# Quads 1 to 6: deviations by logarithm and exponential on ScalarE, a Newton step and two more heads on GpSimd

### What is the reference?

```python
def _ln(x, w, b):
    mu = jnp.mean(x, axis=-1, keepdims=True)
    var = jnp.mean(jnp.square(x - mu), axis=-1, keepdims=True)
    return (x - mu) * jax.lax.rsqrt(var + EPS) * w + b
...
q = _ln(q, qln_w, qln_b)
k = _ln(k, kln_w, kln_b)
...
p = jax.nn.softmax(scores, axis=-1)
```

### What was edited?

For quads 1 to 6 the two `pow` instructions are replaced. ScalarE takes the logarithm of the variances and the exponential of minus half of it, placed in its program behind the softmax exponential; GpSimd refines this by one Newton step (four more small instructions behind the guess, one ahead of it). Heads 6 and 7 go from ScalarE to GpSimd, ahead of heads 8 to 11. ScalarE's function tables are loaded by hand: one set at the start, the other in step (1, 3).

```diff
+        def by_logarithm(t, j):
+            return 1 <= 4 * t + j < 7
...
-                    pool.tensor_tensor(rstd[:, b, 0:4], st_a[:, 0:4], minus_half[:, 0:4], ALU.pow).then_inc(rstd_step, 1)
-                    pool.tensor_tensor(rstd[:, b, 4:12], st_a[:, 4:12], minus_half[:, 4:12], ALU.pow).then_inc(rstd_step, 1)
+                    if not by_logarithm(t, j):
+                        pool.tensor_tensor(rstd[:, b, 0:4], st_a[:, 0:4], minus_half[:, 0:4], ALU.pow).then_inc(rstd_step, 1)
+                        pool.tensor_tensor(rstd[:, b, 4:12], st_a[:, 4:12], minus_half[:, 4:12], ALU.pow).then_inc(rstd_step, 1)
+                    else:
+                        pool.tensor_scalar(half_var[:, :], st_a[:, :], -0.5, 0.0, ALU.mult, ALU.add).then_inc(refine_step, 1)
+                        pool.wait_ge(guess_made, by(4, t, j))
+                        pool.tensor_tensor(square[:, :], guess[:, :], guess[:, :], ALU.mult).then_inc(refine_step, 1)
+                        pool.wait_ge(refine_step, by(16, t, 4 * j - 2))
+                        pool.tensor_tensor(square[:, :], square[:, :], half_var[:, :], ALU.mult).then_inc(refine_step, 1)
+                        pool.wait_ge(refine_step, by(16, t, 4 * j - 1))
+                        pool.tensor_scalar(square[:, :], square[:, :], 1.0, 1.5, ALU.mult, ALU.add).then_inc(refine_step, 1)
+                        pool.wait_ge(refine_step, by(16, t, 4 * j))
+                        pool.tensor_tensor(rstd[:, b, :], square[:, :], guess[:, :], ALU.mult).then_inc(rstd_step, 2)
...
+                    if by_logarithm(t, j):
+                        for h in range(6, 8):
+                            last = pool.tensor_scalar(raw[:, b, h, :], raw[:, b, h, :], rstd[:, b, h:h + 1],
+                                                      shift[:, b, h:h + 1], ALU.mult, ALU.add)
+                        last.then_inc(xhat_mid, 1)
                     for h in range(8, 12):
...
+                def deviations():
+                    if has(t, j) and by_logarithm(t, j):
+                        act.wait_ge(rstd_step, by(44, t, 11 * j + 8))
+                        act.activation(ln_var[:, :], st_a[:, :], ACT.Ln).then_inc(ln_made, 1)
+                        act.wait_ge(ln_made, by(4, t, j))
+                        act.activation(guess[:, :], ln_var[:, :], ACT.Exp, scale=-0.5).then_inc(guess_made, 1)
...
+                if (t, j) == (1, 3):
+                    functions(EXP_TANH_SET)
                 if has(t1, j1):
                     act.wait_ge(soft_step, by(16, t1, 4 * j1 + 2))
                     act.wait_ge(p_ready, by(4, t2, j2 + 1))
                     act.activation(ex[:, :, :], shifted[:, :, :], ACT.Exp, scale=SCALE).then_inc(exp_done, 1)
+                deviations()
...
-                    for h in range(4, 8):
+                    for h in range(4, 6 if by_logarithm(t, j) else 8):
```

More of the change, by code:

```diff
@@ L72 @@
 EVICTED_AHEAD = ((0, 1), (0, 2))
+LN_EXP_SET, EXP_TANH_SET = 6, 0
 DEPTH = 4
@@ L146, in bass_xattn_moe @@
         st_a = sb("st_a", [P, 12])
+        ln_var, guess = sb("ln_var", [P, 12]), sb("guess", [P, 12])
+        half_var, square = sb("half_var", [P, 12]), sb("square", [P, 12])
         st_b = sb("st_b", [P, 12])
@@ L238, in bass_xattn_moe @@
         ln1_pow, ln2_pow, rstd_step, p_ready = sem("ln1_pow"), sem("ln2_pow"), sem("rstd_step"), sem("p_ready")
+        ln_made, xhat_mid = sem("ln_made"), sem("xhat_mid")
+        guess_made, refine_step = sem("guess_made"), sem("refine_step")
         x1_kept, act_ready = sem("x1_kept"), sem("act_ready")
@@ L536, in _, with functions @@
         def _(act):
+            def functions(table_set):
+                act.add_instruction(mybir.InstLoadActFuncSet(name=nc.get_next_instruction_name(), ins=[], outs=[],
+                                                             act_func_set_id=table_set))
+            functions(LN_EXP_SET)
             act.wait_ge(const_step, 1)
@@ L1256, in transpose_qk @@
                         pe.wait_ge(cat_scaled, by(8, t3, 2 * j3 + 2))
+                        if by_logarithm(t1, j1):
+                            pe.wait_ge(xhat_mid, by(4, t1, j1))
                     else:
```

### Where does the old version spend its time?

One profiled execution on the slowest core, in us unless ns is written; L12 is line 12 of the kernel. 1 busy time (PEld: TensorE's weight loads), 2 busy tenths in 40 slices (PEclk: granted clock), 3 DMA queues, 4 the chain that ended last, 5 costly groups with the idle time before them and its releaser, 6 DMA issues.

```text
span 275.9 us, 6443 instructions; the slowest of 8 cores (274.8 to 275.9 us)
## 1 busy us (share of the span) xinstructions
PE 251.5 (91%) x2149; PEld 190.0 (69%) x2149; DVE 219.7 (80%) x703; ACT 180.1 (65%) x436; POOL 160.6 (58%) x333
## 2 busy tenths in 40 slices
PE   2998788978889989999999999999999987999996
PEld 1757354644646657778777768688776776999995
DVE  5874859989999899998787999996948696686531
ACT  2557579888697978695847885958629576521410
POOL 6558975579486667837656195919394552223231
PEclk9999999999999999999999999999999999999999
DMA  5999999995000200000000000000000000000000
GB/s 75 175 189 237 231 233 229 233 243 185 2 1 0 62 0 2 2 0 5 0 2 0 21 23 18 1 2 1 2 0 20 2 19 4 2 0 1 21 0 19
DMA packets 6896, 15.63 MB, mean 57 GB/s; under 512 B 1424, under 2 KB 3568, under 8 KB 6736
## 3 DMA queue, kind: packets, MB, share of 16 engines
q1 hardware_dynamic: 4560, 9.99, 12.7%
q0 software_dynamic: 2304, 5.24, 12.1%
HBM read 19.60 MB, written 0.52 MB: 73 GB/s over the span
## 4 chain that ended last, share of the span: by engine, by line
PE 57%; DVE 18%; ACT 10%; POOL 7%; issue 6%; DMA 1%; SPq 0%; ACTq 0%; POOLq 0%; DVEq 0%
PE bank L1344 17%; PE bank L1356 9%; PE bank L1306 6%; PE bank L1264 5%; PE bank L1446 5%; PE bank L1297 5%; DVE stats L885 4%; PE bank L1318 4%; ACT cat L614 3%; ACT raw L750 3%; DVE raw L895 3%; PE bank L1222 3%; PE bank L1494 2%; POOL rstd L496 2%; ACT qkT L555 1%
## 5 line engine op out<-in xcount | busy, mean ns | idle before, releaser
L1344 PE MATMUL bank<-xnT,w_up 128*128 128x128 f32 x448 | 55.0, 277 | 0.0
L1306 PE MATMUL bank<-w_attn,xp 128*128 128x512 f16 x192 | 49.1, 380 | 6.1 <-ACT raw L564 3.2
L1344 PEld LDWEIGHTS bank<-xnT,w_up 128*128 128x128 f32 x448 | 52.2, 192 | 1.1 <-DVE gu L928 0.2
L460 POOL TENSOR_TENSOR act_ff<-gu,combs 128x256 f32<-128x256 f32 x28 | 21.0, 758 | 48.2 <-DVE gu L928 36.5
L885 DVE BATCH_NORM_STATS2 stats<-raw 128x6 f32<-128x128 f32 x192 | 41.0, 277 | 2.7 <-ACT raw L564 2.5
L614 ACT ACTIVATE cat<-bank,inv_smooth 128x128 bf16<-128x128 f32 x128 | 35.7, 382 | 5.7 <-PE bank L1318 5.7
L555 ACT ACTIVATE qkT<-bank,vec,ln_scale 128x512 f32<-128x512 f32 x48 | 37.0, 788 | 0.8 <-PE bank L1264 0.4
L1264 PEld LDWEIGHTS bank<-ident,raw 128*128 128x128 f32 x192 | 22.3, 141 | 18.5 <-DVE raw L895 6.1
L1264 PE MATMUL bank<-ident,raw 128*128 128x128 f32 x192 | 28.6, 277 | 6.0 <-DVE raw L895 2.9
L1306 PEld LDWEIGHTS bank<-w_attn,xp 128*128 128x128 f16 x192 | 16.7, 98 | 24.5 <-ACT raw L564 4.4
L502 POOL TENSOR_SCALAR raw<-raw,rstd,shift 128x128 f32<-128x128 f32 x64 | 32.5, 519 | 1.7
(11 more groups left out here) (138 smaller groups left out, 470.4 us busy)
## 6 DMA issues: line engine op xcount, KB each, us to landing
w_attn<-in_w_blocks POOLq DMA_DIRECT2D x12, 256.0 KB, 10.9
w_kv<-in_kv_blocks SPq DMA_DIRECT2D x4, 512.0 KB, 9.5
w_proj<-in_proj_blocks POOLq DMA_DIRECT2D x4, 512.0 KB, 17.8
w_up<-in_w1T SPq DMA_DIRECT2D x1, 1760.0 KB, 12.7
w_up<-in_w3T SPq DMA_DIRECT2D x1, 1760.0 KB, 24.3
w_down<-in_w SPq DMA_DIRECT2D x1, 1664.0 KB, 32.1
xin<-in_x SPq DMA_DIRECT2D x4, 128.0 KB, 5.5
cin<-in_cond SPq DMA_DIRECT2D x4, 128.0 KB, 5.5
```

The lines of the kernel that those rows point to most:

```text
L1306: last = nc.tensor.matmul(dst, xp[:, ty, part, c, :], w_attn[:, i, c, :], start=(c == 0 and part == 0), stop=(c == KC - 1 and part == 1))
L1344: last = nc.tensor.matmul(dst, w_up[:, w, c, at:at + P], xnT[:, fu % 2, c, :], start=(c == 0), stop=(c == KC - 1))
```

### How long did it take before?

| what | before |
|---|---|
| median of 3 runs (lowest to highest) | 277.55 us (277.23 to 277.99) |
| the profiled execution's own time | 277.58 us |
| its span in the trace, slowest core | 275.9 us |
| granted TensorE clock, all cores | 1.00 |
| busy over the span: PE, DVE, ACT, POOL | 91%, 80%, 65%, 58% |
| busy from 64 to 75 us (11.00 us): PE, DVE, ACT, POOL | 8.92, 10.79, 8.55, 7.07 us |
| busy from 75 to 89 us (14.00 us): PE, DVE, ACT, POOL | 12.43, 12.93, 11.86, 10.71 us |
| busy from 120 to 180 us (60.00 us): PE, DVE | 59.59, 53.14 us |
| L750, ScalarE normalises one head | 64 times, 511 ns |
| L496, GpSimd `pow` of 8 heads | 16 times, 1663 ns |

### What was expected?

VectorE was taken to carry most of the chain of waits in quads 1 to 6, before TensorE becomes the limit. Costs of 6 us, more than half given back, left about 2.3 us more: 279.9 us, range 277.4 to 282.4 us.

### Did it help?

About level: a run takes 0.5% more time than it did.

The changed kernel takes 279.01 us (median of 4 runs, 278.82 to 279.39) against 277.51 us of the kernel before on the same chip: a ratio of 1.005, 95% interval 1.0039 to 1.0062. It is slower by about 1.5 us. The traces' spans are 277.4 us and 275.9 us, so they hold all of it.

What follows compares the result with a forecast made beforehand.

Steps and rivals of the forecast that it cites:

- The main cause: Quad 4, VectorE's key heads: they wait for ScalarE's exponentials, logarithm and the Newton step, rstd at 65.7 us, 1.6 us late.
- The estimate of the new chain: Quad 4, from the softmax exponential's end to rstd: 0.5 us for two small activations, 1.1 us for the Newton step.
- The cost of overlap: VectorE's four heads while GpSimd normalises, 2.29 us against 1.06 us: up to 1 us more in quads 3 to 6, about 3.
- The lateness in quad 5: Quad 5: rstd at about 77.6 us against 76.84 us, moving the split that TensorE waited for; 0.8 us in the sum.
- Quad 1: VectorE's heads in quad 1: a loss of some 0.7 us by lateness.
- Quad 6: Quad 6, like quads 2 and 3: nothing lost by late release of the heads.
- The gain on ScalarE: ScalarE loses two heads of 0.51 us: evictions 0.3 to 0.5 us earlier per quad, quad 3's query heads up to 1 us.
- The other side that the prediction named: Quads paced by ScalarE's evictions and the 8-head pow, VectorE's lateness absorbed: 0.4 us gained per quad, 275.3 us; faster 0.17.
- The table load: ScalarE's function table load in step (1, 3): should hide in ScalarE's wait.
- the large give-back: Waits on VectorE and gains on ScalarE: give back more than half of the 6 us, leaving about 2.3 us more.

### Why was the prediction right, and which of its terms were not?

The forecast was 279.9 us (277.4 to 282.4), slower; measured were 279.01 us, 1.5 us slower than before. A step below runs from the start of one softmax exponential on ScalarE to the start of the next.

**The main cause: right.** The prediction said that the key heads of quad 4 never waited for the whole of the two pow instructions, only for the first (1.01 us), and that behind ScalarE's softmax exponential they would come 1.6 us late. The trace after has them start 2.22 us behind the start of that exponential instead of 0.53 us, with VectorE idle for 1.61 us ahead of exactly these heads, and the step is 1.83 us longer. With quad 4 alone changed the kernel took 279.48 us, 2.0 us more than before; with quad 4 alone put back, 277.89 us; and with only the four key heads of quad 4 given their pow back, everything else changed, 278.02 us. The change as a whole is slower because in quad 4 VectorE, which carries that stretch, needs rstd ahead of the softmax sum, and got it behind ScalarE's exponential, logarithm and exponential and GpSimd's Newton step. The rest of the change is level: quads 1 to 3 gain 1.0 us (1.3 us in their own steps, 0.3 us of it lost again in quad 4's), and quads 5 and 6 lose as much (0.34 and 0.66 us). That it is VectorE's order at j = 0 which makes quad 4 the dear one is read from the traces; no run changed the order, and none put the logarithm ahead of the softmax exponential, though quad 4's variances were there at 61.90 us and that exponential began at 62.23 us.

**The estimate of the new chain: right in its sum.** 0.5 us for the two small activations and 1.1 us for the Newton step were put down. Measured from the end of the exponential to rstd in quad 4: 62.85 to 63.19 us and 63.28 to 64.41 us, 1.56 us together.

**The cost of overlap: this step failed.** The prediction held that VectorE's heads take 2.29 us when GpSimd normalises at the same time and 1.06 us when it does not, and so added about 3 us for quads 3 to 6. Nothing of that came. Before, VectorE's four heads took 2.29, 2.00, 1.06, 1.10, 1.06 and 1.11 us in quads 1 to 6; after, 1.11 or 1.12 us in all six. In the first two it was mostly one head of 1.10 us; in quad 1 it began 0.03 us behind GpSimd's softmax product of 1.04 us and ended 0.09 us behind it, while the heads beside GpSimd's heads took 0.42 to 0.52 us instead of 0.34 us. After the change VectorE starts first, and it is GpSimd's heads that are stretched (two in 1.09 to 1.30 us instead of 0.88 us). The Trainium skill, page "SBUF — State Buffer", section "Who interferes with whom", says of a VectorE instruction in a mode that uses both port pairs that whoever issues first gets the shared pair for the whole instruction and the other fully blocks; the trace agrees, with 1.10 us for an instruction of 0.34 us behind the product. The pairing to look at was which instruction starts first, not whether two groups overlap.

**The lateness in quad 5: right, but less of it reached the step.** 0.8 us were expected; VectorE's heads start 2.24 us behind the exponential instead of 1.50 us, 0.74 us later, and the step is 0.34 us longer. With heads 6 and 7 back on ScalarE it was 0.65 us longer than before, so moving them gave back 0.31 us.

**Quad 1: lateness right, its sign on the end wrong.** VectorE starts 0.78 us later, as forecast (0.7 us), but ends 0.40 us earlier, since none of its heads meets the product any more, and the step is 0.43 us shorter.

**Quad 6: a loss that was not seen.** It was said to lose nothing by lateness; it loses 0.66 us in another way. GpSimd's six heads stand ahead of its softmax product and of the deviation of the second layer normalisation, which ended 0.65 us later behind the exponential, and VectorE waited 0.72 us for it instead of 0.44 us. With heads 6 and 7 back on ScalarE the same step was 0.22 us shorter than before.

**The gain on ScalarE: right in kind, too small.** The prediction had evictions 0.3 to 0.5 us earlier per quad and query heads up to 1 us earlier in quad 3. Counted from the exponential, ScalarE's first eviction behind its heads came 0.73 to 0.89 us earlier in quads 2, 3, 4 and 6, 0.44 us in quad 1 and 0.20 us in quad 5; the shift that releases the query heads ended 0.87 us earlier in quad 3. Quad 3's step is 0.82 us shorter, and with heads 6 and 7 back on ScalarE only 0.06 us. The other side that the prediction named (steps paced by ScalarE's evictions and by the pow of 8 heads) is what quad 3 did; only quads 4 to 6 outweighed it. With quads 1 to 3 alone changed the kernel was 1.0 us faster than before (ratio 0.9964, 0.9939 to 0.9988), so gains there do reach the end, as was argued from TensorE's 59.59 of 60.00 busy us later on.

**The table load: right.** It took 1.28 us from 99.69 us on and was over before VectorE had made the differences that the exponential waits for, with 0.60 us of waiting left. Timeline of ScalarE after:

```profile
99.69 1.28 ACT L564 ACT_TABLE_LOAD   x1
101.58 0.63 ACT L756 ACTIVATE ex<-shifted 128x512 f32<-128x512 f32 x1 [0.60 <-DVE shifted L1165]
```

So the sum came near in part by luck: 6 us of cost with 3.7 us given back was forecast, and 2.8 us of cost with 1.3 us of gain were there. The term of 3 us for overlap and the large give-back set against it were both wrong and cancelled.

### What carries over to other kernels?

A chain that is shorter in busy time can still release its first user later: for each consumer, take the instruction that it really waited for (here the first pow, 1.01 us of 2.7 us), and the other engine's queue in front of the new one. A change that is the same in every pass is not worth the same in each: here it gained 0.8 us in one step and lost 1.8 us in the next, where VectorE normalises ahead of the softmax sum and not behind it, so look at each pass and make the change where it pays. The distance between the starts of one instruction that comes once per step, before and after, finds such a step at once, and its sum is a check on the measured time. It has one trap: where that instruction itself moves against the others of its step, a gain in one distance is in part a loss in the next (0.3 us here).

### What did the runs show of the hardware that was not expected?

- VectorE and GpSimd block each other by order of start. Beside the head of 1.10 us, with the key heads of quad 4 back to pow the clip of 128x1024 took 1.29 us when it began 0.03 us behind GpSimd's product of 1.04 us, against 0.41 us in the same step of the changed kernel. The other way round, in quad 6 after, the clip began 0.04 us ahead of the product and took 0.39 us, while the product took 1.25 us instead of 1.04 us.
- After the change TensorE stood idle for 2.55 us around quad 5's exponential, until VectorE's differences came, and its clock then fell from 2.4 to 1.2 GHz for a while: the granted clock of 75 to 89 us was 0.88, against 1.00 before. Timeline of TensorE after, and a row from the list of busy time by stretch (start to end, width; busy time of PE, PEld, DVE, ACT, POOL; granted clock; DMA share; GB/s):

```profile
76.01 1.86 PE L1536 MATMUL bank<-w_proj,catq 128*128 128x256 bf16 x8 [2.55 <-DVE shifted L1165]
77.67 2.68 PE L1339 MATMUL bank<-w_kv,condT 128*128 128x512 f32 x4
...
75.00:89.00 14.00, 12.46 (x91) 7.54 (x92) 12.45 (x40) 10.97 (x27) 9.03 (x30) 0.88 0.00 1
```

Four matmuls of 128x512 in float32 took 2.68 us instead of 1.88 us there. It did not set the time: cores 2 and 7 had the same idle time (2.55 and 2.54 us), kept a clock of 1.000 and had spans of 277.0 and 276.7 us, within the 276.4 to 277.4 us of the others; quad 5's distance was 11.40 us on all eight cores; and with heads 6 and 7 back on ScalarE all cores were at 0.999 or 1.000 and the kernel was as slow.
- On GpSimd a pow of 128x4 took 1.02 us and one of 128x8 1.65 us (medians of 16 in the kernel before; 1.01 to 1.34 and 1.64 to 1.75 us), while a product or sum of 128x12 mostly took 0.20 or 0.21 us and the chain of the Newton step advanced by 0.28 to 0.35 us each, in quads 2 and 6 once by 0.56 us.
